# The bias and row combination of a second expert mixture, moved from a stage of its own into the attention stage behind it

## What was changed

`combine(2)` is gone, and with it `finish_vector`; `combine(3)` stays as it was under the name `combine_last`. The work of `combine(2)` is now in `channel_heads`:

- The bias of all 16 batches is made at the block's start. DVE pads each token's 18 weights to 32, PE turns them with four transposes, ACT copies the result once, and 16 matmuls of 32 rows, four beside each other in the array, fill all eight banks with two batches each. DVE adds each bank to two batches of x in one instruction.
- A batch's rows are joined by five DVE instructions (`join`): two row additions, `bn_stats`, `bn_aggr`, and an addition of a constant. For batches 0 and 1 they stand ahead of the loop, for batch b+4 at n = 2, 3, 4, 5, 7 of batch b.
- POOL makes the factors of each batch by itself (`head_factors`, four instructions), batches 0 to 2 ahead of the loop, batch b+3 in its pass b.
- SP loads the rows with four DMAs into the space of the expert weights, and loads the experts of the fourth layer only when the last row is added (b = 11, n = 3).

```diff
 @block.sync
+    for i, (t0, t1) in enumerate(loads):          # loads = ((0, 2), (2, 6), (6, 11), (11, NB))
+        sp.dma_start(pairs_of[:, t0:t1], of_token[:, t0:t1, 0:2, :]).then_inc(rows_in[i], 16)
+    sp.wait_ge(joined, join_place(NB - 1, 1))
     load_experts(sp, 3)
 @block.gpsimd
+    def head_factors(k):
+        one = slice(k, k + 1)
+        pool.wait_ge(head_var, k + 1)
+        step(nc.gpsimd.tensor_tensor(rstd[:, one], var[:, 0, one], neg_half[:, 0:1], ALU.pow))
+        step(nc.gpsimd.tensor_scalar(offset[:, one], head_mean[:, k, 0:1], rstd[:, one], -1.0, ALU.mult, ALU.mult))
+        nc.gpsimd.tensor_scalar(rs[:, :, k], half[:], rstd[:, one], 1.0, ALU.mult, ALU.mult).then_inc(factors, 1)
+        nc.gpsimd.tensor_scalar(nm[:, :, k], half[:], offset[:, one], 1.0, ALU.mult, ALU.mult).then_inc(factors, 1)
...
+        if b + 3 < NB:
+            head_factors(b + 3)
 @block.tensor
+    pe.wait_ge(padded, 2)
+    for q in range(4):
+        last = nc.tensor.transpose(T[:, q * P:(q + 1) * P], comb_wide[:, 4 * q:4 * q + 4, :]..., ident[:])
+    last.then_inc(c_turned, 1)
+    pe.wait_ge(c_copied, 1)
+    for q in range(4):
+        for g in range(G):
+            rows = slice(32 * g, 32 * g + 32)
+            last = nc.tensor.matmul(bank[4 * (q // 2) + g][:, (q % 2) * D:(q % 2 + 1) * D], combT[rows, q, :],
+                                    small["l2_b2"][rows, :], start=True, stop=True, tile_position=(32 * g, 0))
+            if q % 2:
+                last.then_inc(bias_ready, 1)
     for t, b, n in steps():
+        if t < 8 - AHEAD:
+            pe.wait_ge(b_added, t + AHEAD + 2)
         pair(t)
 @block.vector
-    finish_vector(dve, *fin)
...
+    nc.vector.memset(comb_wide, 0.0).then_inc(padded, 1)
+    dve.wait_ge(padded, 1)
+    nc.vector.tensor_copy(comb_wide[:, :, 0:18], comb[:, :, 0:18]).then_inc(padded, 1)
+    def add_bias(i):
+        t = i % 4 + 8 * (i // 4)
+        dve.wait_ge(bias_ready, i + 1)
+        nc.vector.tensor_tensor(x[:, t:t + 5:4, :], x[:, t:t + 5:4, :], bank[i]..., ALU.add).then_inc(b_added, 1)
+    for i in range(2):
+        add_bias(i)
+    for i in range(5):
+        for k in range(2):
+            join(k, i)
+    for i in range(2, 8):
+        add_bias(i)
     for t, b, n in steps():
...
         if 0 <= s < N * NB:
             peaks(s)
+        if 2 <= b + 4 < NB and n in (2, 3, 4, 5, 7):
+            join(b + 4, (2, 3, 4, 5, 7).index(n))
```

More of the change, by code:

```diff
@@ L1197, in channel_heads @@
                                  "rx", "l", "ltaken", "tri", "marked", "sel", "counted", "cntc", "rown", "placed",
-                                 "pown", "fin", "var", "rstd"))
+                                 "pown", "padded", "ct", "cc", "bias", "ba", "joined", "hvar"))
+            loads = ((0, 2), (2, 6), (6, 11), (11, NB))
+            rows_in = [sem(f"rows{i}") for i in range(len(loads))]
             half = carve([P, 2])
@@ L1270, in _ @@
                 pool.wait_ge(marked, 4)
+                head_factors(2)
                 def keys(b):
@@ L1450, in norm @@
                                              scale=rs[:, j, b:b + 1]).then_inc(normed, 1)
-                act.wait_ge(factors, 1)
-                norm(0)
-                norm(1)
+                act.wait_ge(c_turned, 1)
+                nc.scalar.copy(combT.rearrange("p q m -> p (q m)"), T[:]).then_inc(c_copied, 1)
+                for b in range(2):
+                    act.wait_ge(factors, 2 * (b + 1))
+                    norm(b)
                 for t, b, n in steps():
@@ L1504, in _, with join @@
-                dve.wait_ge(cleared, 4)
+                def add_bias(i):
+                    t = i % 4 + 8 * (i // 4)
+                    dve.wait_ge(bias_ready, i + 1)
+                    nc.vector.tensor_tensor(x[:, t:t + 5:4, :], x[:, t:t + 5:4, :],
+                                            bank[i][:].rearrange("p (q d) -> p q d", q=2), ALU.add).then_inc(b_added, 1)
+                def join(k, i):
+                    if i == 0:
+                        dve.wait_ge(b_added, 2 if k < 2 else 8)
+                        dve.wait_ge(rows_in[sum(k >= t0 for t0, _ in loads) - 1], 16)
+                    else:
+                        dve.wait_ge(joined, join_place(k, i - 1))
+                    if i < 2:
+                        nc.vector.scalar_tensor_tensor(x[:, k, :], pairs_of[:, k, i, :], weight[:, k, i:i + 1], x[:, k, :],
+                                                       ALU.mult, ALU.add).then_inc(joined, 1)
+                    elif i == 2:
+                        nc.vector.bn_stats(stats[:, k, :], x[:, k, :]).then_inc(joined, 1)
+                    elif i == 3:
+                        nc.vector.bn_aggr(head_mean[:, k, :], stats[:, k, :]).then_inc(joined, 1)
+                    else:
+                        nc.vector.tensor_scalar(var[:, 0, k:k + 1], head_mean[:, k, 1:2], LN_EPS, None, ALU.add
+                                                ).then_inc(head_var, 1)
@@ L2380, in _, with combine_last @@
                     dve.wait_ge(stored[i], total // U * 16)
-    def combine(layer):
-        n = shape_of(layer)[0]
-        sets = 4 if layer == 2 else NB
+    def combine_last():
+        n = 4
         with ExitStack() as st:
-            sem = lambda n: nc.alloc_semaphore(f"c{layer}_{n}")
+            sem = lambda n: nc.alloc_semaphore(f"c3_{n}")
             block = st.enter_context(nc.Block())
[L2389 to L2393, removed]
-            of_token = slots_out[0:NB * P * 4].rearrange("(t p i) d -> p t i d", p=P, i=4)
[L2395 to L2418, removed]
-                        act.wait_ge(c_turned, t + 1)
-                        nc.scalar.copy(cT[:, t % 2, :], CT[t % 2][0:E, 0:P]).then_inc(cT_ready, 1)
-            ready = [sem(f"ready{i}") for i in range(sets)]
+            rows = weights[:, 0:NB * n * D].rearrange("p (t i d) -> p t i d", t=NB, i=n)
+            of_token = slots_out[0:NB * P * 4].rearrange("(t p i) d -> p t i d", p=P, i=4)
+            ready = [sem(f"ready{i}") for i in range(NB)]
             added = sem("added")
@@ L2475, in third_mixture @@
             mixture(3, rt, carve, LAST, scattered, 12)
-            combine(3)
+            combine_last()
     def front():
```

87 lines of the change are left out of this document (36 added, 51 removed).

## What the kernel has to compute

```
# L2_ffn: x + shared + sum over experts e of combine[e] * (y_e + b2[e])
return jnp.einsum('bsef,efd->bsed', y, w2) + b2          # bias per expert
routed = jnp.einsum('bsed,bse->bsd', _experts_all(...), combine)   # top 2 of 16
return x + shared + routed
# next: x + tanh(g_xattn[3]) * L3_xattn(layernorm(x), ctx, ctx)
# L3_xattn: 8 heads over channels; per head softmax(q k^T / sqrt(16)) over Lk = 256 columns
```

## The kernel as it stood

| | us |
|---|---|
| median of 3 runs (lowest, highest) | 1327.19 (1327.13, 1328.01) |
| the profiled execution's own time | 1327.39 |
| its span | 1325.3 |
| busy in the span: PE, DVE, ACT, POOL | 1109.5, 763.0, 497.5, 561.8 |
| block `combine(2)` to the first instruction of `channel_heads` | 862.9 to 891.9 |
| `channel_heads` to the first instruction of `mixture(3)` | 891.9 to 1112.3 |

### Profiler output for the unedited kernel

How to read it: one execution, slowest core, us unless ns; L and a number is a source line. 1 busy time by engine, 2 the same in 40 slices (tenths; PEclk the granted TensorE clock), 3 DMA queues, 4 the chain that set the end, 5 groups by cost and what they waited for, 6 DMA issues and landing times. The chain is left out here.

```text
span 1325.3 us, 25502 instructions
## 1 busy us (share of the span) xinstructions
PE 1109.5 (84%) x7234; PEld 807.3 (61%) x7235; DVE 763.0 (58%) x2773; ACT 497.5 (38%) x1324; POOL 561.8 (42%) x854
## 2 busy tenths in 40 slices
PE   4567899999999964999987899877987795799980
PEld 4355788877777742566656766524554553588860
DVE  6757443244444434688845554476777734655547
ACT  0045222223333320666552244313765532244430
POOL 5551037703333344555462344502221466455550
PEclk9998699999999985999998999956999956899995
DMA  9688962213333345111010244344000122366648
GB/s 402 195 272 281 341 197 107 106 55 105 108 108 105 107 150 241 49 49 49 2 55 25 87 118 137 97 147 187 1 2 2 40 77 74 112 161 161 164 121 317
DMA packets 92375, 169.33 MB, mean 128 GB/s; under 512 B 11287, under 2 KB 70825, under 8 KB 91305
## 3 DMA queue, kind: packets, MB, share of 16 engines
q1 hardware_dynamic: 72585, 107.63, 26.6%
q0 software_dynamic: 17664, 48.91, 10.2%
q10 hardware_dynamic: 2043, 11.75, 2.2%
HBM read 82.64 MB, written 85.61 MB: 127 GB/s over the span
## 5 line engine op out<-in xcount | busy, mean ns | idle before, releaser
L2105 PE MATMUL bank<-weights,xT 128*128 x832 | 241.3, 413 | 0.2 <-ACT xT L2199 0.2
L1927 POOL DMA_INDIRECT slots_out<-weights,y_rows x128 | 122.8, 959 | 135.4 <-DVE y_rows L2371 90.2
L2105 PEld LDWEIGHTS bank<-weights,xT 128*128 128x128 f32 x832 | 142.9, 192 | 24.6 <-issue 0.7
L1921 POOL DMA_INDIRECT slots_in<-xn_wide,row_in x110 | 106.3, 966 | 107.0 <-DMA slots_in<-xs_wide 50.3
L1927 POOL DMA_INDIRECT slots_out<-pack,y_rows x80 | 76.7, 959 | 145.2 <-DVE y_rows L2371 137.8
L2199 ACT COPY xT<-bank 128x256 f32<-128x256 f32 x208 | 77.4, 372 | 117.5 <-PE bank L2097 117.1
L2016 PE MATMUL bank<-xT,weights 128*128 128x256 f32 x416 | 107.1, 404 | 2.3 <-ACT xT L2163 2.3
L1406 PE MATMUL bank<-ctx,weights 32*128 32x256 f32 x512 | 77.9, 446 | 34.6 <-DVE weights L1514 22.3
L1460 ACT ACTIVATE weights<-bank 128x512 f32<-128x512 f32 x128 | 72.6, 596 | 66.0 <-PE bank L1414 66.0
L2348 DVE TENSOR_TENSOR weights<-weights,bank 128x128 f32<-128x128 f32 x128 | 36.8, 288 | 103.4 <-ACT weights L2203 103.4
L1514 DVE TENSOR_REDUCE weights<-bank 128x2 f32<-128x512 f32 x128 | 85.3, 684 | 16.2 <-PE bank L1406 15.4
(11 more groups left out here) (425 smaller groups left out, 2457.8 us busy)
## 6 DMA issues: line engine op xcount, KB each, us to landing
slots_in<-xs_wide SPq DMA_DIRECT2D x16, 2112.0 KB, 19.0
weights<-slots_in SPq DMA_DIRECT2D x96, 132.0 KB, 2.3
xs_wide<-slots_in SPq DMA_DIRECT2D x72, 132.0 KB, 2.2
rows<-slots_out SPq DMA_DIRECT2D x16, 512.0 KB, 3.4
weights<-slots_out SPq DMA_DIRECT2D x16, 512.0 KB, 10.8
weights<-in_l_gu SPq DMA_DIRECT2D x1, 7040.0 KB
pack<-slots_in SPq DMA_DIRECT2D x40, 132.0 KB, 2.1
weights<-in_l_gu ACTq DMA_DIRECT2D x1, 4608.0 KB, 14.4
```

Source lines behind the costliest of these rows:

```text
L1921: pool.indirect_dma_start(out=slots_in, in_=xn_wide[:, t, :], in_offset=None, out_offset=bass.IndirectOffsetOnAxis(ap=row_in[:, t, i:i + 1 ...
L1927: pool.indirect_dma_start(out=slots_out, in_=y[:, n % U, :], in_offset=None, out_offset=bass.IndirectOffsetOnAxis(ap=y_rows[:, n % U:n % U ...
L2105: last = nc.tensor.matmul(out, xT[:, n.c % 2, c, :], flat(gu_w[:, ds(e, 1), c, :]), start=(c == 0), stop=(c == C - 1 and layer != 2))
```

## A guess before measuring

DVE was taken to bound `combine(2)`; in the loop PE by shares, chained to DVE's reduces. -29.0 + 0.7 + 5.1 + 1.8 + 0.2 + 6.0 + 2.4 = -12.8 us gave 1314.5 us, range 1307 to 1321.

## On the chip

The edit saved 1.1% of the run time.

The changed kernel takes 1312.37 us (median of 4 runs, 1311.41 to 1313.55), the kernel before on the same chip 1327.59 (1327.13 to 1328.01): a ratio of 0.9886, 95% interval 0.9869 to 0.9903. 1314.5 was forecast, between 1307 and 1321. The profiled execution took 1311.41 us, its span is 1309.6, 15.7 less than before. Times in rows are again from the start of the span.

The account below looks back on a forecast made before the run.

Parts of the forecast that it names:

- The block goes: Removing `combine(2)`, a block bound by DVE with nothing of another block beside it, saves 29.0 us.
- The edge: Between mixture and next block: the 2.1 us stay, and clearing the first two mixtures' semaphores adds +0.7 us.
- most of an edge is the meeting of the engines: Reason for taking the added semaphore clearing at a block boundary near the low end of 0 to 2.1 us: +0.7.
- The start: Start of `channel_heads`: padding, bias, joins, factors and norm put the first reduce at 13.9 us instead of 8.8, +5.1.
- Lead to b = 2: First reduce to b = 2: joins of batches 2 and 3 partly delay DVE's early reduces (+1.8); +3.2 us in all.
- The loop: b = 1 to 8: n = 3's row addition and n = 4's `bn_stats` delay PE's n = 6 pair; 0.75 a batch, +6.0 us.
- b = 8 to 12: Late batches, where DVE also carries the router's choices and joins count in part: +2.7 us over this stretch.
- 1 (hidden): In the loop, DVE's idle time hides the joined work; period stays 9.7 us, total 1307.5 us; chance 0.14.
- 2 (clock): In the loop, PE falls to 1.2 GHz in one or two more batches, about 4 us each: 1320 us; chance 0.13.
- 4 (slower): DVE becomes the loop's bound, all five join instructions pay in full, PE's clock falls in some batches: 1332 us; chance 0.07.
- 3 (ports): In the loop, n = 3's row addition and POOL's SBUF reads exclude each other: 3.1 us, so 1317.6 us; chance 0.06.

Follow-up runs that it names:

- in front: Against the changed kernel, all five join instructions of batches 2 to 15 moved ahead of the loop, behind the bias additions: 1327.80 us, ratio to before 1.002.
- Late: Against the changed kernel, each batch's second row addition and three statistics instructions moved behind the peaks of n = 7: 1305.47 us, ratio to before 0.9853.
- both at n = 2: Against the changed kernel, both row additions put behind the peaks of n = 2, the statistics behind n = 7: 1305.26 us in one execution.
- the second profile: The changed kernel run again, unchanged, on one chip beside the kernel with the later placement: 1311.35 us, ratio to before 0.9893.

## Review

### Why the prediction was right, and where it was off

- **The block goes: right.** It gave -29.02 us for -29.0. That this was its DVE work with nothing beside it, and not its being a block, is shown by the kernel with all joins in front.
- **The edge: too small.** It cost +1.27 for +0.7. The step that failed is "most of an edge is the meeting of the engines": a boundary with nothing in it costs 0.33, so that of the two parts of an edge the meeting is the small one. The semaphores' clearing, which moved to this edge, is what remains. The edge that had it before supports this:

```profile
889.60 0.74 DVE L2458 BATCH_NORM_STATS2 stats<-x 128x6 f32<-128x256 f32 x2
```

  From the end of that (890.34) to 891.95 it is 1.61 us; less 0.33 this leaves 1.28, the size of the 1.27. It is an argument from sizes; an edge without the clearing was not tried.
- **The start: right in sum, wrong in its last link.** Two bias additions ended 6.5 us after the first instruction (forecast 6.5), the first scores came at 12.08 (12.5), the first reduce at 14.16 (13.9). But the forecast let the reduce wait for DVE's six bias additions, to 13.8. DVE was through at 13.40 and then waited 0.76 for PE. From the first scores to the first reduce it took 2.08 us, and before 900.75 - 898.58 = 2.17; the sum has no such term. With it the forecast would have been 12.5 + 2.2 = 14.7. That the sum came out within 0.3 is in part luck. Without the bias the first reduce comes at 11.84: the bias costs 2.3 us of them.
- **Lead to b = 2: +2.87 for +3.2, right in sum only.** The forecast had +1.8 for the lead, +0.2 for b = 0 and +1.2 from there to the boundary. From one `put_peaks` to the next it was +1.58 up to the first, then -1.37, +2.16 and +0.50. The clock has a part in it that the forecast left out: it is full for good 22.7 us after the first reduce, and before it was 17.4, with a short full stretch (about 886.5 to 889) in between. What each did is not told apart.
- **The loop: right mechanism, wrong size.** This is the term that was mis-sized: 0.52 a batch, not 0.75, and PE's pair of n = 6 waits 0.75 us, not 1.0. The forecast read the stretch from 943.57 on as one "without a gap" and charged the `bn_stats` with its whole 0.33. But in the row of 944.81 in the earlier trace rows the two reduces take 1.41 us, and two back to back take 1.28 (946.93 in the same batch): the second started about 0.13 late, most likely for scores that were still being made. The `bn_stats` fell into that, and cost 0.16 (to the pair, 2.15 to 2.31); the gap alone would leave 0.20. The row addition of n = 3 cost 0.36 for 0.42. 6 x 0.52 = 3.1 is the measured 3.0.
- **b = 8 to 12: +2.56 for +2.7, the number right and the account wrong.** From one `put_peaks` to the next the forecast gives about +1.2 (the rest of b = 8 and the two row additions of b = 9), then +0.7, and the remaining +0.85 behind it. Measured were +0.93, +1.58, -0.28 and +0.33. The forecast held that the clock would stay full up to b = 9; it fell to half at 985.5, in b = 9, after 2 us in which PE was busy for 1.1, and stayed there for 10.3 us; half of the stretch with the +1.58 lies in it. In the last 3 us before it rose again PE was busy throughout. The kernel with all joins in front, which has no such load in the loop, keeps the clock of before there. Late has 1.5 us less over these batches and both at n = 2, which differs from late by the place of one addition, has none of that (54.38 us, as the changed kernel has 54.34); its clock fell at other points. So place and clock are not told apart here, and that the sum fits is luck.
- **Behind the loop: not foreseen.** -1.45, and again in the second profile (44.27). PE's clock is at half from about 1050 on (before, from 1065), and the full one came back a little sooner in the stretch to mixture 3. From the windows, before and after, 26 and 24 us and then 6 behind them:

```profile
1064.00:1090.00 26.00, 24.16 (x124) 13.66 (x128) 8.74 (x48) 9.26 (x20) 17.33 (x20) 0.52 0.23 84
1090.00:1096.00 6.00, 3.72 (x28) 2.09 (x20) 3.12 (x14) 0.87 (x3) 0.00 (x0) 0.78 0.00 0
```

```profile
1050.00:1074.00 24.00, 23.03 (x118) 12.95 (x119) 7.89 (x47) 8.64 (x17) 17.34 (x20) 0.51 0.25 91
1074.00:1080.00 6.00, 3.39 (x32) 2.15 (x30) 3.45 (x18) 1.04 (x3) 0.00 (x0) 0.98 0.00 0
```

  By the granted clock of stretches of half a microsecond the full one (2.4 GHz) is there from 1092.3 before, 25.7 us behind the last `put_peaks` (1066.53), and from 1074.3 after, 22.6 us behind it (1051.66). Before, PE is busy throughout the 3.1 us between the two, at half clock; an estimate is that the same work at full clock takes half of that, about 1.5 us less, the size of the gain. The two go together in the other kernels too (43.3 us in late, 46.15 in front, whose clock stayed at half), but no run changed the clock alone, so the cause is open.
- **Ahead of and behind the block.** -0.89 and +0.62 are what one program differs by between executions (1.25 for the last write; 0.52 behind the block, where the second profile of the changed kernel has 214.18 us). They belong to no term.
- **Rivals.** 1 (hidden) is what late is, and not what the change is: the idle time was there, elsewhere. 2 (clock) did come, in one batch more (b = 9), as its text has it, and its sign, a clock that does not stay full up to b = 9, is there. Its price (about 4 us for a batch, 1320 in all) did not come: from b = 8 to 12 the kernel grew by 2.56 in all, no more than forecast without it. 4 (slower) did not come: 1.60 us stayed idle before `add`. 3 (ports) came, but not where it was forecast. In the first batches POOL makes keys while DVE joins:

```profile
883.05 1.42 POOL L1275 TENSOR_SCALAR weights<-ctx,weights 128x256 f32<-128x256 f32 x2
884.11 1.11 DVE L1532 SCALAR_TENSOR_TENSOR x<-weights,weight,x 128x256 f32<-128x256 f32 x1
884.42 0.52 POOL L1280 COPY weights<-ctxT 128x128 f32<-128x128 f32 x2
...
890.24 1.08 POOL L1275 TENSOR_SCALAR weights<-ctx,weights 128x256 f32<-128x256 f32 x2
```

  POOL's two take 1.42 instead of 1.08 and the row addition 1.11 instead of 0.47, in both profiles of the changed kernel; the median of the 32 is 474 ns. One more, at 891.04, took 0.56. So it is 0.64 and 0.09 us, and not 3.1. The Trainium skill's rule ("SBUF — State Buffer", section "Who interferes with whom") says that a VectorE instruction with two inputs from SBUF contends with a GpSimd instruction that reads SBUF. The row of 884.11 agrees with it. It does not show in the pair for which the forecast had priced it, the addition of n = 3 and POOL's second instruction of the router's statistics. From the batch shown above:

```profile
934.06 0.26 POOL L1289 TENSOR_SCALAR rows<-rows 128x1 f32<-128x1 f32 x1
```

  By the records this one is still running when the row addition of 934.16 starts, and the addition takes 0.47 us all the same; so it is in every batch from b = 2 to 8, and POOL's takes the 0.26 that it took before. POOL's spans in a profile are rough, so whether the two really overlap stays open.

The median came out 2.1 us under the forecast, and the profile's difference (15.7) 2.9 over the forecast's 12.8. The ledger's rows make up the 2.9: 1.5 from b = 2 to 8, 0.3 ahead of it, 0.2 from b = 8 to 14, 1.45 behind b = 14 and 0.3 outside the block, less 0.6 for the edge and 0.3 for the start.

### What to carry to other kernels

Work moved under a loop costs neither its duration nor nothing: it costs what exceeds the idle time directly ahead of the next instruction that somebody waits for. So read the queue of the engine from one such instruction to the next, give each gap its length (a group that takes longer than its instructions back to back has one inside), and put the work in the gap that is longest. Here the same five instructions cost 0, 0.52 or 1.20 us a batch by place alone, wherever the clock stayed full. Moving four of them behind n = 7 took another 5.7 us off the whole time, of which 3.1 are shown to be place. Where the clock falls, read the granted clock of each stretch before you put a difference down to an edit.

### What the runs showed of the hardware

- A boundary between blocks with nothing in it costs 0.33 us (3.37 to 3.70), far less than the 2 us that one edge seems to take.
- A row addition on one column took 0.21 us, against 0.47 on 256: nearly half of it does not go with the width.
- The same instructions, from a block's first one on, reached the third batch after 50.77 us and after 50.02, with an empty block ahead in the second case; the granted clock was full for good after 36.9 and 33.2 us.
- A clock that fell to half for 10.3 us in b = 9 left the sum over b = 8 to 12 at what was forecast without it: DVE was busy for 9.28 of those 10.3 us, and for 9.22 of the matching 10.3 us before.
